# Second graph convolution: scale and bias applied in four PSUM banks instead of through SBUF copies

## The edit

With `final=True` the function now takes four PSUM banks `psZ` instead of two, and no `zs` and `v` in SBUF. ScalarE scales a bank in place, VectorE adds the bias in place, and the last operation reads the bank beside `xs`. TensorE now waits for `res` of block s-4 before it writes a bank, and ScalarE no longer waits for `res`. The first convolution keeps its two banks and its operations.

```diff
-        zs = sb("zs", [P, 2, T, D]) if final else None
-        v = sb("v", [P, 2, T, D])
+        v = sb("v", [P, 2, T, D]) if not final else None
...
-        psZ = [ps("psZ0"), ps("psZ1")]
+        Z = 4 if final else 2
+        psZ = [ps(f"psZ{i}") for i in range(Z)]
...
                     if final and live(s - 2):
                         dve.wait_ge(zs_ready, s - 1)
-                        nc.vector.tensor_tensor(v[:, p, :, :], zs[:, p, :, :],
-                                                bias[:, :].unsqueeze(1).to_broadcast([P, T, D]), ALU.add).then_inc(v_ready, 1)
+                        rows = psZ[r2][:, :].rearrange("p (t f) -> p t f", t=T)
+                        nc.vector.tensor_tensor(rows, rows, bias[:, :].unsqueeze(1).to_broadcast([P, T, D]),
+                                                ALU.add).then_inc(v_ready, 1)
...
-                        nc.vector.scalar_tensor_tensor(out=flat(res[:, r2, :, :]), in0=flat(v[:, p, :, :]), scalar=0.0,
+                        nc.vector.scalar_tensor_tensor(out=flat(res[:, r2, :, :]), in0=psZ[r2][:, :], scalar=0.0,
                                                        in1=flat(xs[:, r2, :, :]), op0=ALU.max,
                                                        op1=ALU.add).then_inc(res_ready, 1)
...
                         act.wait_ge(z_done, s)
-                        if live(s - 3):
-                            act.wait_ge(res_ready, s - 2)
                         for t in range(T):
-                            ins = nc.scalar.activation(zs[:, q, t, :], psZ[q][:, t * D:(t + 1) * D], ACT.Copy,
+                            ins = nc.scalar.activation(psZ[r0][:, t * D:(t + 1) * D], psZ[r0][:, t * D:(t + 1) * D], ACT.Copy,
                                                        scale=c["rsdeg"][:, ds((s - 1) * T + t, 1)])
...
-                        if live(s - 2):
-                            pe.wait_ge(zs_ready if final else v_ready, s - 1)
+                        if live(s - Z):
+                            pe.wait_ge(res_ready if final else v_ready, s - Z + 1)
                         for t in range(T):
-                            ins = nc.tensor.matmul(psZ[p][:, t * D:(t + 1) * D], sums[:, p, t * P:(t + 1) * P], weights,
+                            ins = nc.tensor.matmul(psZ[z][:, t * D:(t + 1) * D], sums[:, p, t * P:(t + 1) * P], weights,
```

More of the change, by code:

```diff
@@ L1579, in step @@
                 def step(s, p):
-                    r1, p, q = (p + 1) % K, p % 2, (p + 1) % 2
+                    r1, z, p, q = (p + 1) % K, p % Z, p % 2, (p + 1) % 2
                     if live(s + 1):
```

## The program it belongs to

```python
def _gcn_layer(x, W, b, src, dst, deg_inv_sqrt, n_nodes):
    xw = x @ W
    norm = deg_inv_sqrt[src] * deg_inv_sqrt[dst]
    msg = xw[src] * norm[:, None]
    agg = jax.ops.segment_sum(msg, dst, num_segments=n_nodes)
    return agg + b
...
h = jax.nn.relu(_gcn_layer(h, W2, b2, src, dst, deg_inv_sqrt, n_nodes))   # second convolution
...
x = x + _L1_gnn_ref(h, edge_index, ...)
```

## Where the time went without the edit

| what | value |
|---|---|
| time, median of 3 | 3907.21 us |
| profiled execution, its own time | 3904.54 us |
| its span | 3901.7 us |
| granted TensorE clock, whole span | 0.989 |
| busy share of the whole span: PE, DVE, ACT, POOL | 93%, 86%, 79%, 58% |
| second convolution, 3500 to 3700 us: PE, DVE, ACT, POOL busy | 174.09, 170.53, 134.94, 155.65 us of 200 |
| same stretch: DMA busy share, rate | 0.93, 302 GB/s |
| first convolution, 3000 to 3200 us: DMA busy share, rate | 0.73, 224 GB/s |
| 3350 to 3850 us: bias add of line 1530, VectorE | 161 times, 685 ns each |

### Its profile

One profiled execution on the slowest core, in us unless ns is written; L12 is line 12 of the kernel. 1 busy time (PEld: TensorE's weight loads), 2 busy tenths in 40 slices (PEclk: granted clock), 3 DMA queues, 4 the chain that ended last, 5 costly groups with the idle time before them and its releaser, 6 DMA issues. The chain is left out here.

```text
span 3901.7 us, 102065 instructions
## 1 busy us (share of the span) xinstructions
PE 3613.5 (93%) x24664; PEld 3245.9 (83%) x24764; DVE 3366.3 (86%) x9995; ACT 3082.4 (79%) x7263; POOL 2253.9 (58%) x2520
## 2 busy tenths in 40 slices
PE   2699999999999899999999999997999987888888
PEld 2699999999999788888888888886888886887887
DVE  6899999999999588888888888886888886888888
ACT  0688888888888699999999999996777775666666
POOL 6555555555555344444444444444777776777776
PEclk9999999999999999999999999998999998999999
DMA  1455555554555477877877777775777776999998
GB/s 31 126 164 166 164 162 166 165 162 162 167 165 162 162 249 251 250 246 250 249 250 249 251 251 247 250 250 165 233 225 226 227 224 200 301 302 299 302 302 285
DMA packets 389430, 844.55 MB, mean 216 GB/s; under 512 B 69499, under 2 KB 70912, under 8 KB 389346
## 3 DMA queue, kind: packets, MB, share of 16 engines
q1 hardware_dynamic: 310664, 667.95, 49.6%
q0 software_dynamic: 76448, 174.95, 18.4%
q10 hardware_dynamic: 2266, 1.06, 0.1%
HBM read 535.57 MB, written 308.51 MB: 216 GB/s over the span
## 5 line engine op out<-in xcount | busy, mean ns | idle before, releaser
L1498 POOL DMA_INDIRECT c_gat<-g_rows,c_ix x882 | 921.6, 1045 | 339.5 <-issue 221.2
L1253 POOL DMA_INDIRECT b_gat<-h,b_ix x588 | 608.7, 1035 | 273.7 <-POOL b_ix L1250 150.6
L1019 POOL DMA_INDIRECT a_xg<-in_x_dram,a_ix x588 | 591.0, 1005 | 274.5 <-POOL a_ix L1016 150.7
L48 PE MATMUL a_psB<-w_hi,a_at_lo 128*128 128x256 f32 x1568 | 514.1, 328 | 0.3 <-DVE a_at_lo L1080 0.3
L1599 PE MATMUL c_psT<-c_hot,c_gat_lo 128*128 128x480 f32 (+13 forms) x1470 | 488.5, 342 | 0.0
L1599 PE MATMUL c_psT<-c_hot,c_gat_hi 128*128 128x480 f32 (+13 forms) x1470 | 451.0, 327 | 0.0
L49 PE MATMUL a_psB<-w_lo,a_at_hi 128*128 128x256 f32 x1568 | 441.2, 281 | 0.0
L50 PE MATMUL a_psB<-w_hi,a_at_hi 128*128 128x256 f32 x1568 | 440.9, 281 | 0.0
L1608 PE MATMUL c_psZ<-wg,c_sums 128*128 128x128 f32 x3136 | 428.0, 280 | 0.9 <-ACT c_zs L1564 0.9
L1512 DVE TENSOR_SCALAR c_hot<-iota,key_c 128x480 fp32r<-128x480 f16 (+7 forms) x882 | 402.2, 503 | 12.5 <-PEq L757 12.5
L1588 PE MATMUL c_psT<-ident,c_own 128*128 128x128 f32 x1568 | 255.1, 286 | 163.1 <-DVE c_gat_lo L1517 149.7
(11 more groups left out here) (183 smaller groups left out, 10927.4 us busy)
## 6 DMA issues: line engine op xcount, KB each, us to landing
h<-a_hout SPq DMA_DIRECT2D x196, 512.0 KB, 3.1
b_own<-h SPq DMA_DIRECT2D x196, 512.0 KB
c_own<-g_rows SPq DMA_DIRECT2D x392, 256.0 KB
x<-b_xs SPq DMA_DIRECT2D x196, 256.0 KB, 2.0
g_rows<-b_hn SPq DMA_DIRECT2D x196, 256.0 KB, 3.6
g_rows<-c_res SPq DMA_DIRECT2D x196, 256.0 KB
c_xs<-x SPq DMA_DIRECT2D x196, 256.0 KB
a_xg<-in_x_dram SPq DMA_DIRECT2D x195, 256.0 KB, 3.4
```

The source lines that it names most:

```text
L48: nc.tensor.matmul(acc, lo, moving_hi, start=start, stop=False)
L1019: pool.indirect_dma_start(xg[:, r, T + w, :], None, x, bass.IndirectOffsetOnAxis(ap=ix[:, r, w:w + 1], axis=0)).then_inc(gath_loaded[r], 16)
L1253: pool.indirect_dma_start(gat[:, r, w, :], None, h1, bass.IndirectOffsetOnAxis(ap=ix[:, r, w:w + 1], axis=0)).then_inc(gath_loaded[r], 16)
L1498: pool.indirect_dma_start(gat[:, r, w, :], None, g, bass.IndirectOffsetOnAxis(ap=ix[:, r, w:w + 1], axis=0)).then_inc(gath_loaded[r], 16)
```

## Expected

POOL's gathers were taken to bound the second convolution; 441 gathers at 59 ns less gave 26 us, cut to 22 us for DMA waits, so 3885 us was predicted, range 3873 to 3901 us.

## Timing with the edit

Run time went down by 0.85%.

| | before | after |
|---|---|---|
| median of 4 runs each | 3907.14 us | 3873.01 us (3865.48 to 3880.49) |
| ratio, 95% interval | | 0.9915 (0.9896 to 0.9933) |
| profiled execution, its span | 3901.7 us | 3863.3 us |
| second convolution, from its first gather to the end of the span | 3278.39 to 3901.7: 623.3 us | 3273.55 to 3863.3: 589.8 us |

The kernel is faster by 34.1 us in the medians, 0.85% by the ratio, and the interval excludes no change. In the two profiled executions 33.5 of the 38.4 us lie in the second convolution; the other 4.9 us were gained ahead of it, in code that the change does not touch, where the mean gather of the first convolution happened to take 1004 ns in place of 1014 ns.

The account below looks back on a forecast made before the run.

Parts of the forecast that it names:

- What bounds the stage: Second convolution: POOL sets the pace, its indirect DMAs 389.4 us and gaps 110.8 us filling the 500 us looked at.
- The mechanism: A gather starting under VectorE's bias add with two SBUF inputs takes 1.31 us, with one large SBUF input 0.94 us.
- VectorE's own time: Second convolution: should hardly move; a 128x512 addition from PSUM took 692 ns, the last operation from SBUF 693 ns.
- the way to a slower kernel: In-place PSUM operations 0.3 us slower each make VectorE the limit, step 3.11 to 3.25 us, 3935 us; chance slower 0.04.
- The waits: Second convolution: the looser waits on `zs` and `res` bring nothing, since neither shows as a wait of weight.
- The term that was too small: Second convolution's 441 gathers fall from 1073 ns to the first convolution's 1014 ns: 441 times 59 ns, 26 us.
- The deduction that was too large: DMA, busy 0.93 of the stage, goes near 0.97; gathers land later, cutting the 26 us gain to 22 us.

## Looking back

### Why the prediction came out right, and which term was too small

The cause of the measured gain is shown: in the second convolution GpSimd's indirect gathers set the pace, and most gathers that started while VectorE ran an operation with two SBUF inputs were held until that operation ended. The change put one input of each of two such operations into PSUM; the mean of the stage's 441 gathers fell from 1073 to 995 ns, their sum by 34.2 us, and the stage got 33.5 us shorter. With the same four banks and waits but the operands back in SBUF, nothing was gained (3908.95 us); with the operands in PSUM and the old banks and waits, the kernel took 3876.98 us against 3908.64 us of the kernel before, measured beside it. The launch went from 3907.14 to 3873.01 us.

**What bounds the stage.** The prediction took POOL for the pace-setter, though it is busy only 78% of the stage, because its gathers and the gaps of about 0.3 us between them fill the whole stage. This held: over five variants the stage changed with the gathers' length, from +4.8 us to -33.5 us. VectorE and TensorE had the larger busy shares, 85% and 87% of the stage, but between 3350 and 3800 us TensorE waited 55.0 us for the low part of gathered rows and VectorE 45.9 us for the high part, while POOL had no idle time beyond its gaps of about 0.3 us.

**The mechanism.** The prediction said that a gather waits for an SBUF read path that VectorE's second SBUF input holds. With only the bias add's input in PSUM the gathers under that add took 0.943 us on average and those under the last operation 1.181 us; with only the last operation's input there, 1.147 and 0.958 us. The single repairs gained 13.2 and 14.7 us, and both together, with the old banks and waits, 31.7 us. The Trainium skill, "SBUF — State Buffer", section "Who interferes with whom", says that a VectorE instruction with two SBUF inputs contends with a GpSimd instruction that reads SBUF, and that one with at most one such input, outside its 2-port modes, does not. For the bias add these runs agree, with 1.144 us for a gather under it before and 0.945 us after.

**VectorE's own time.** It was forecast to stay, and did: 690 ns for the bias add in place in PSUM (685 ns before) and 692 ns for the last operation (693 ns before). So the way to a slower kernel, VectorE becoming the limit, was not taken.

**The waits.** They were forecast to bring nothing. With the four banks and the looser waits alone the kernel took 3908.95 us, ratio 1.0001 (0.999 to 1.0013).

**The term that was too small.** The prediction said "441 times 59 ns is 26 us", taking the first convolution's gather of 1014 ns as the goal; it went down by 78 ns over the whole stage, which makes 34.2 us. The first convolution is not the same environment, though the prediction took its one-hot builds and splits for the same. There, gathers that start during one-hot builds add 53 ns to the mean, since they fall into those builds more often (144 of 365, against 112 of 347 in the changed stage) and wait longer in them (1.074 against 1.053 us); its own bias operation from PSUM adds 7 ns. A count by what VectorE was running would have come closer: between 3350 and 3800 us the two operations held 55 and 32 of the 134 ns by which the mean gather exceeded 0.94 us in the kernel before, 87 ns together, which times 441 is 38 us. It would have been too high by 4 us. In this stretch the mean fell by 82 ns, since 11 ns more came up under the one-hot builds, against 9 ns less under the low-part subtraction, and 3 ns stayed under the two operations; over the whole stage it fell by 78 ns.

**The deduction that was too large.** For the DMA, busy 0.93 of the stage, 4 us were taken off, as gathers that land later were to come back as waits. The DMA's share did rise to 0.97 and its rate from 302 to 321 GB/s. But POOL waited no longer: its idle time before the 441 gathers is 150.3 us in both kernels, and from the first gather's start to the last one's end the stage got 34.3 us shorter, as the gathers' sum says. Only what follows the last gather grew, from 15.9 to 16.7 us. So less than 1 us came back, and whether the DMA is the reason for that is not shown. ScalarE's wait for gathered data was 115.8 us of 450 us in the changed kernel, against 112.4 us before, but spread over more blocks. The waits behind it even fell, as the next lines show for the changed kernel (total us, times, longest us); TensorE's wait for the low part was 55.0 us and VectorE's wait for the high part 45.9 us before.

```profile
ACT c_gat_hi L1551 <- DMA c_gat<-g_rows,c_ix: 115.8, 135, 2.4
...
PE c_psT L1587 <- DVE c_gat_lo L1517: 34.8, 54, 1.8
DVE c_gat_lo L1517 <- ACT c_gat_hi L1551: 20.3, 42, 1.4
```

Both errors pointed the same way, 8 us in the gathers and 3 us in the deduction, so 3885 us was forecast and 3873.01 us measured. That lies inside the range of 3873 to 3901 us by 0.01 us, with single runs from 3865.48 to 3880.49 us: the direction and the cause were foreseen, but that the median fell inside the range was luck.

### What to carry to other kernels

Add an engine's busy time and its fixed gaps between instructions before calling it idle: 78% busy was a full engine here. When such an engine's instruction has a duration that varies although its work does not, sort it by what the neighbouring engines were running at its start, and forecast from that table rather than from another stage. An operand moved from SBUF to PSUM can pay on GpSimd even if VectorE and ScalarE gain nothing that matters.

### What the runs showed of the hardware

- A held gather ended about 0.82 us after the end of the VectorE operation that held it: 3407.26 + 1.31 = 3408.57 us against the bias add's end at 3407.75 in the kernel before, 3412.91 against 3412.09 with the bias input alone in PSUM. In the kernel before, 84 gathers under the bias add between 3350 and 3800 us took more than 0.96 us, and 81 of them ended 0.81 to 0.83 us after its end. An undisturbed gather takes 0.94 us. So the gather seems to need the path about 0.12 us after its start, an estimate from these two figures, and loses what the other operation then has left.
- The wait goes the other way too, but seldom. Of the 290 bias adds and last operations between 3350 and 3800 us of the kernel before, six took 711 to 737 ns. Beside each of them a gather had started within 15 ns of its start, and that gather took the undisturbed 0.94 us:

```profile
3448.91 0.74 DVE L1530 TENSOR_TENSOR c_v<-c_zs,bg_sb 128x512 f32<-128x512 f32 x1
3448.93 0.94 POOL L1498 DMA_INDIRECT c_gat<-g_rows,c_ix  x1 [0.30 <-issue]
```

- With the bias input alone in PSUM such longer operations (over 700 ns) were all last operations, with the last input alone in PSUM all bias adds, and with both in PSUM there was none. The means hardly show it: 685 and 693 ns in the kernel that made the gathers wait.
- For these two operations what holds is the second SBUF input and not the output. A bias add that reads PSUM and the bias in SBUF and writes SBUF let gathers through at 0.943 us; one that reads twice from SBUF and writes PSUM held them at 1.147 us.
- A second SBUF tensor is not the only thing that holds a gather. The one-hot builds read one tensor and a column of one value per partition, and a gather under them took 1.053 us in the changed kernel against 0.942 us with VectorE idle. No run here shows why.
- ScalarE's 128x128 scaling took 346 ns into PSUM against 373 ns into SBUF. It brought no time that these runs can tell apart from nothing.
- Of the 134 ns of waiting in the mean gather, 51 ns are left, 48 of them under the one-hot builds and the low-part subtraction. Whether they too can be had was not tried.
